# Clearing the gather ring earlier, storing the ranks from SyncE, and another order for the last tiles of layer one

## The edit

In the first hand-over, the store of the ranks into the side columns of `rows1` goes from GpSimd to SyncE, late in SyncE's loop over the tiles of layer zero, with a semaphore of its own. GpSimd no longer waits for the table's reload before it clears; it clears the spare part of the ring first and waits for the reload afterwards. The second of its two clears (4096 elements in each partition) goes to VectorE, whose own clear grows from 4096 to 8192 elements. At the end of layer one, TensorE does `project(27)` behind `total(31)` instead of ahead of it, and ScalarE does the square root and normalization of tiles 30 and 31 one step earlier, ahead of `query2(28)` and `turned(29)`. SyncE's order of stores in layer one is as before.

```diff
@@ a_gpsimd
             pool.wait_ge(s["ranked"], 2)
-            side = rows1.rearrange("(t p two) w -> p t two w", p=P, two=2)[:, :, 0:1, 2 * D:ROW]
-            pool.dma_start(side.rearrange("p t a o -> p t (a o)"), listf[:, :, :]).then_inc(s["tab_in"], 16)
@@ make_table
             pool.dma_start(tabw[:, 0:T, :], table.rearrange("(t p) n -> p t n", p=P)).then_inc(s["tab_in"], 16)
-            pool.wait_ge(s["tab_in"], 32)
@@ clear
             pool.wait_ge(s["agg_done"], T)
-            pool.memset(adj8[:, T - SPARED:T, :, :].rearrange("p t c i -> p (t c i)").bitcast(F32), 0.0)
-            pool.memset(carve(CLEAR, CLEAR), 0.0).then_inc(s["cleared"], 1)
+            pool.memset(adj8[:, T - SPARED:T, :, :].rearrange("p t c i -> p (t c i)").bitcast(F32), 0.0).then_inc(s["cleared"], 1)
+            pool.wait_ge(s["tab_in"], 16)
+            pool.wait_ge(s["side_out"], 16)
             pool.wait_ge(s["cleared"], 2)
             for u in range(2):
                 pool.wait_ge(st_out[u], 32 * (T // 2))
@@ a_sync
+            def side_ranks():
+                sp.wait_ge(s["ranked"], 2)
+                side = rows1.rearrange("(t p two) w -> p t two w", p=P, two=2)[:, :, 0:1, 2 * D:ROW]
+                sp.dma_start(side.rearrange("p t a o -> p t (a o)"), listf[:, :, :]).then_inc(s["side_out"], 16)
...
             for a in range(T + 2):
+                if a == LISTED + 3:
+                    side_ranks()
@@ a_vector
-            dve.memset(carve(0, CLEAR), 0.0).then_inc(s["cleared"], 1)
+            dve.memset(carve(0, 2 * CLEAR), 0.0).then_inc(s["cleared"], 1)
@@ first_layer, tensor
-                    if t >= 4:
+                    if 4 <= t != T - 1:
                         project(t - 4)
                     if t + 1 < T:
                         ask(t + 1)
                     if t < T:
                         total(t)
+                    if t == T - 1:
+                        project(t - 4)
                     if 3 <= t < T + 3:
                         turn(t - 3)
@@ first_layer, scalar
-                    if t % 2 and 3 <= t <= T + 1:
-                        root(t - 3)
-                        normalize(t - 3)
-                        normalize(t - 2)
+                    if t % 2 and 3 <= t < T or t == T:
+                        last = t - 2 if t == T else t - 3
+                        root(last)
+                        normalize(last)
+                        normalize(last + 1)
                     if t >= 4:
                         query2(t - 4)
                     if 3 <= t < T + 3:
                         turned(t - 3)
@@ first_layer, vector
-                dve.wait_ge(s["tab_in"], 32)
+                dve.wait_ge(s["tab_in"], 16)
+                dve.wait_ge(s["side_out"], 16)
```

More of the change, by code:

```diff
@@ L1647, in _ @@
                     pool.sem_inc(u3["mask_in"], 16 * SPARED)
-                    pool.wait_ge(s["tab_in"], 16)
+                    pool.wait_ge(s["side_out"], 16)
                     meet(pool, 1)
```

## What the kernel has to compute

```python
def L0(x, adj):                       # mean over neighbours, two linear maps
    mask = (adj > 0).astype(x.dtype)
    agg = mask @ x / jnp.maximum(jnp.sum(mask, 1, keepdims=True), 1.0)
    cat = jnp.concatenate([x @ W_self + b_self, agg @ W_nb + b_nb], -1)
    return jax.nn.relu(cat @ W_comb + b_comb)

def L1(x, adj):                       # 8 heads, hard maximum over the neighbours
    Q, K, V = heads(x @ WQ.T), heads(x @ WK.T), heads(x @ WV.T)
    attn = softmax(where(adj > 0, Q @ K.T * SCALING + (Q @ we.T + be), -inf))
    hard = (attn == attn.max(-1, keepdims=True)) / 8
    return hard @ V

def L2(x, adj):                       # one head, softmax over the neighbours
    return softmax(where(adj == 0, -inf, (x @ Wq.T) @ (x @ Wk.T).T / 16)) @ (x @ Wv.T) @ Wo.T + bo

def L3(x, adj):
    s = adj @ x[:, 0]
    return jax.nn.relu(x @ w_self.T + s[:, None] * jnp.sum(w_neigh, 1)[None, :])

x = layernorm(x + L0(x, adj)); x = layernorm(x + L1(x, adj))
x = layernorm(x + L2(x, adj)); x = layernorm(x + L3(x, adj))
```

## The kernel as it stood

| what | value |
|---|---|
| time, median of 3 runs | 1046.01 us (1043.44 to 1046.23) |
| the profiled execution | 1049.03 us, span 1047.2 us |
| busy PE / DVE / ACT / POOL | 801.8 / 692.3 / 338.7 / 435.6 us |
| gathers of layer one: POOL L1136 out of `rows` | x133 and x42, mean 1004 ns each |
| idle time before them | 43.4 us (40.3 of it issue) and 12.8 us (12.5 of it issue) |
| gathers of layer two: POOL L1136 out of `x` | x143, mean 1050 ns; idle before them 69.4 us (42.4 of it issue) |
| GpSimd's store of the ranks, L310 | start 369.60 us, 1.72 us; the first table scatter starts at 371.63 us |
| last pair of layer one: RECIPROCAL L1351 | start 680.23 us, 0.17 us |
| last pair of layer one: square root L1282 | start 683.21 us, 0.20 us |

### Its profile

How to read it: one execution, slowest core, us unless ns; L and a number is a source line. 1 busy time by engine, 2 the same in 40 slices (tenths; PEclk the granted TensorE clock), 3 DMA queues, 4 the chain that set the end, 5 groups by cost and what they waited for, 6 DMA issues and landing times. The chain is left out here.

```text
span 1047.2 us, 14762 instructions
## 1 busy us (share of the span) xinstructions
PE 801.8 (77%) x4416; PEld 530.0 (51%) x4416; DVE 692.3 (66%) x2178; ACT 338.7 (32%) x938; POOL 435.6 (42%) x436
## 2 busy tenths in 40 slices
PE   6979999999999997227787889845666677643884
PEld 5735555555555453116665667624444445432763
DVE  4687778888888833367888899804654556741475
ACT  0513333234332343000112223324443444421375
POOL 1400000000000066777777777257777777730000
PEclk9989999999999998559899999967888988986987
DMA  8666787867873132556888989543479644415012
GB/s 282 68 71 114 120 136 119 135 129 126 128 128 87 62 114 90 152 168 197 243 267 270 279 296 299 171 144 115 120 140 178 162 133 151 137 50 183 1 66 95
DMA packets 77950, 155.15 MB, mean 148 GB/s; under 512 B 13041, under 2 KB 41715, under 8 KB 77872
## 3 DMA queue, kind: packets, MB, share of 16 engines
q0 software_dynamic: 31200, 95.35, 43.8%
q1 hardware_dynamic: 46672, 58.87, 16.3%
HBM read 184.28 MB, written 34.77 MB: 209 GB/s over the span
## 5 line engine op out<-in xcount | busy, mean ns | idle before, releaser
L495 PE MATMUL ps<-s_region,s_adj 128*128 128x512 f16 x1024 | 244.2, 382 | 0.0
L1136 POOL DMA_INDIRECT s_region<-x,s_region x143 | 150.2, 1050 | 69.4 <-issue 42.4
L495 PEld LDWEIGHTS ps<-s_region,s_adj 128*128 128x128 fp8e4 x1024 | 98.4, 98 | 115.3 <-issue 20.4
L1490 PE MATMUL ps<-s_region,s_cf 128*128 128x256 f32 x350 | 104.0, 457 | 63.5 <-ACT s_region L1522 63.5
L1136 POOL DMA_INDIRECT s_region<-rows,s_region x133 | 133.6, 1004 | 43.4 <-issue 40.3
L1548 DVE CUSTOM_DVE_ANT_0 ps<-s_region 128x256 f32<-128x256 f32 x175 | 69.0, 457 | 104.3 <-DMA s_region<-x,s_region 103.9
L293 POOL DMA_DIRECT2D s_adj<-in_adj_tiles x32 | 17.4, 543 | 263.2 <-PE ps L422 233.5
L1490 PEld LDWEIGHTS ps<-s_region,s_cf 128*128 128x128 f32 x350 | 75.9, 228 | 90.3 <-ACT s_region L1522 62.7
L1522 ACT ACTIVATE s_region<-s_region 128x256 f32<-128x256 f32 x175 | 73.3, 496 | 1.0
L1226 PE MATMUL ps<-s_region,s_cf 128*128 128x256 f32 x266 | 68.6, 412 | 0.0
L1334 DVE TENSOR_TENSOR s_region<-s_region,ps 128x1280 f32<-128x1280 f32 (+8 forms) x24 | 39.1, 1631 | 39.0 <-DMA s_region<-rows,s_region 36.8
(11 more groups left out here) (243 smaller groups left out, 1588.3 us busy)
## 6 DMA issues: line engine op xcount, KB each, us to landing
s_adj<-in_adj_tiles POOLq DMA_DIRECT2D x38, 512.0 KB, 8.7
rows<-s_region SPq DMA_DIRECT2D x32, 264.0 KB, 2.5
s_region<-in_xx SPq DMA_DIRECT2D x32, 256.0 KB, 5.5
rows<-s_region SPq DMA_DIRECT2D x32, 256.0 KB, 3.2
s_region<-yst SPq DMA_DIRECT2D x4, 1032.0 KB, 9.2
s_adj<-in_xT SPq DMA_DIRECT2D x4, 1024.0 KB, 9.2
x<-s_comb SPq DMA_DIRECT2D x32, 128.0 KB, 4.2
q<-s_weights SPq DMA_DIRECT2D x32, 128.0 KB, 4.5
```

The costliest lines, as they stand in the source:

```text
L495: mm = pe.matmul(BANK_A[a % 2], adj8[:, a, c, :], xp[:, c, :], start=(c == 0), stop=(c == T - 1))
L1136: pool.indirect_dma_start(out=out_ap, out_offset=None, in_=src, in_offset=bass.IndirectOffsetOnAxis(ap=idx, axis=0), bounds_check=last, oo ...
L1490: mm = pe.matmul(bank, ident, block[:, k, :], start=(k == 0), stop=(k == CAPS[t]))
```

## On the chip

The changed kernel takes 1036.63 us (median of 6 runs, 1033.94 to 1039.07). The kernel before takes 1045.88 us (median of 6 runs, 1043.44 to 1048.63). The median gain is 9.25 us.

The account below looks back on a forecast made before the run. GpSimd's issue of gathers was taken to bound the stages behind both hand-overs; gains of 6.8 + 0.9 = 7.7 us, rounded down to 7.5 us, gave 1038.5 us, range 1035.5 to 1041.5 us.

Parts of the forecast that it names:

- The stage is bound by GpSimd's issue of gathers, so an earlier start carries through: Layers one and two: idle time between gathers is nearly all issue, so an earlier first gather carries through almost whole.
- The last row store becomes the wait that ends last: First hand-over: after the change GpSimd's wait for the last stores of layer-zero rows ends last, SyncE's next load issuing at 423.85.
- The size of this term, 6.8 us: First hand-over: layer one's first gather starts near 424.7 instead of 431.49, with up to 1.02 us of issue, 6.8 us earlier.
- VectorE's doubled clear: First hand-over: takes about 6.9 us from 411.95, ending near 418.9; holding back GpSimd's descriptors was a slower-kernel risk, slower 0.02.
- the two clears didn't take turns: First hand-over: if GpSimd's and VectorE's clears had to take turns, GpSimd's would end near 424.1 instead of by 421.5.
- The store of the ranks: First hand-over: with this store off GpSimd, the clear can start 2 us earlier and the table lands between 419.5 and 421.5.
- The end of layer one, 0.9 us: Second hand-over: pair ends near 684.1 instead of 685.44, last x store issues near 685.0; layer two's first gather gains 0.9 us.
- The sum: Both hand-overs: 6.8 + 0.9 = 7.7 us, rounded down to 7.5 us for small losses.

Follow-up runs that it names:

- first part alone: The change with TensorE and ScalarE keeping the old order in layer one: 1037.45 us against 1045.45 us for the kernel before, ratio 0.9916.

## Looking back

### Why the prediction was right in direction and near in size, and where it was off

The main cause of the gain is that GpSimd's first gather of layer one no longer waits for the clears behind the table's reload. Before, the table landed at 421.54 us, 5.22 and 3.77 us of clear and 1.02 us of issue followed, and the gather started 11.33 us after the last row store had been issued. After the change GpSimd clears while the table is still on its way, VectorE does the second clear, and the gather starts 3.41 us after that issue, which is 7.92 us less. The kernel with the part of the change at this hand-over alone took 1037.45 us against 1045.45 us. The place of GpSimd's clear counts most: with it put back behind the reload the distance was 6.44 us, with the second clear put back on GpSimd 4.95 us, and with the store of the ranks put back there 3.62 us. These losses need not add up to 7.92 us, since the waits overlap.

- **The stage is bound by GpSimd's issue of gathers, so an earlier start carries through.** Right for layer one: from the first gather to the last pair's reciprocal both kernels take the same 248.7 us, and six variants of them 248.3 to 248.7 us. From layer two's first gather to the end the two take 358.65 and 358.33 us, but the six variants 355.4 to 358.8 us, so there the carry-through of 1.6 us is seen only as far as layer two's first score, which follows the reciprocal by 27.16 us instead of 28.86. With the part at the end of layer one alone the time was 1043.69 us against 1045.45 us, and the interval of that ratio, 0.9973 to 1.0005, takes in 1.
- **The last row store becomes the wait that ends last.** Right, and shown. With GpSimd's clear left out the distance stayed at 3.42 us while GpSimd's idle time grew from 2.97 to 8.35 us.
- **The size of this term, 6.8 us.** Too small by 1.1 us. The prediction put the gather about 4.5 us behind the issue of the last row store: 3.69 us for the landing, as before, and 0.85 us of issue. The landing took 3.31 us and the gather started 0.10 us after it. The 1.02 us of issue were read from a row in which the gather followed GpSimd's own clear. They go with that clear: 0.97 and 1.05 us were measured in the two trials in which a clear ended last, and 0.10 to 0.11 us behind SyncE's next load wherever the row store did.
- **VectorE's doubled clear.** It took 6.88 us where 6.9 was foreseen, and the two clears didn't take turns, which the prediction had allowed for: GpSimd's took 5.24 us beside it and 5.22 us without it, and VectorE's took 6.88 us with GpSimd's left out as well. The Trainium skill (SBUF — State Buffer, Who interferes with whom) says that a VectorE instruction with at most one SBUF input, outside the two-port modes, doesn't contend with GpSimd; the trace agrees.
- **The store of the ranks.** The prediction let the table land up to 2 us sooner once this store had left GpSimd, and let the row store bind. The binding wait was right and the 2 us were not: from VectorE's copy of the ranks to the issue of the reload it took 45.71 us before, 45.62 us with the store put back on GpSimd, and 44.64 us with the change, so the reload came 1.0 us sooner. With the store put back the gather's distance was 3.62 us instead of 3.41, so 0.2 us of the 2 us were gain.
- **The end of layer one, 0.9 us.** The mechanism held, the size was wrong: it gave 1.64 us. That TensorE's move of `project(27)` behind `total(31)` holds back the last pair was right. With TensorE's old order beside ScalarE's new one the distance from the reciprocal to layer two's first gather was 5.97 us instead of 6.68, and with TensorE's new order alone 9.04 us instead of 8.32. So ScalarE's earlier pair is worth 8.32 - 5.97 = 2.35 us and TensorE's move takes 0.71 us back. The mis-sized steps are the square root, put 1.7 us after the reciprocal and measured at 1.12 us, and the last x store, put 4.8 us after it and measured at 4.02 us. ScalarE's `query2(28)`, which makes the q row that SyncE stores ahead of the last x row, came 0.6 us sooner than reckoned, and SyncE's two stores followed at once. The last q store ended 14.10 us after the reciprocal instead of 13.13, so 1.0 us later where 1.5 us were foreseen, and layer two's first score waited for a gather and not for it.
- **The sum.** 6.8 + 0.9 = 7.7 us against 7.92 + 1.64 = 9.56 us by the traces and 9.25 us by the medians (1045.88 and 1036.63 us). Both errors went the same way, and the forecast of 1038.5 us was 1.9 us too high.

Two things stay open. The first is why GpSimd's first scatter, with the ranks' store gone from GpSimd, started 1.88 us after the end of VectorE's copy of the ranks, when that store had started 0.36 us after the same copy. The second is why the row store landed in 3.30 to 3.32 us in the five kernels (the change and four trials) in which the table landed 0.2 to 0.4 us behind the store's issue, in 3.51 us when the table landed 1.2 us behind it, and in 3.69 and 4.00 us when it landed 1.4 and 1.7 us behind. That the two transfers disturb each other fits these numbers, but no run separated them.

### What to carry to other kernels

When independent waits meet in front of a stage, write down when each ends: the gain of removing the last is the distance to the next, and work that is moved ahead of it counts only up to there (of the second clear's 3.8 us only 1.5 counted, and of the ranks' 2.0 us only 0.2, as half of them never reached the table's reload). Read the delay between a wait and its follower from a row in which the same kind of wait ended. A reordering that is meant to help must be looked at engine by engine: one half of the move at the end of layer one gave 2.35 us and the other took 0.71 us back.

### What the runs showed of the hardware that had not been expected

- A GpSimd DMA that followed GpSimd's own clear started 0.97 to 1.05 us after the clear's end. One that followed a landed store started 0.10 or 0.11 us behind SyncE's instruction that had waited for the same store.
- A small VectorE instruction was stretched beside a GpSimd clear. The same `tensor_scalar` over 480 elements took 0.47 us with the change, with and without GpSimd's clear, and 5.50 us in the kernel before (the row below). It took 5.57 us with GpSimd's clear put back behind the reload, and 3.77 us beside a clear of 3.53 us. The Trainium skill (SBUF — State Buffer, Who interferes with whom) calls the port pair that VectorE's two-port modes share with GpSimd an exclusive lock held for the whole instruction; these rows agree, since VectorE ended 0.26 to 0.27 us after the clear each time. Who started first did not decide it: VectorE's row starts 0.02 and 0.09 us ahead of the clear of 5.22 us in the first two, and 0.03 us behind the clear in the third. It cost nothing here.

```profile
421.52 5.50 DVE L1320 TENSOR_SCALAR s_listf<-s_region,s_beb 128x480 f32<-128x480 f32 x1 [6.09 <-DMA s_region<-table]
```

- VectorE cleared 8192 elements a partition in 6.88 us and 4096 in 3.47 us, 0.84 and 0.85 ns an element.
- Executions of the same code differ by some microseconds before any part of the change acts: the last row store was issued at 414.96 us with the whole change and at 419.72 us with its first part alone, which is the same code up to there. The granted TensorE clock goes with it. From 60 to 100 us it was 1.00 of full speed, which is the 2.4 GHz level, in the two traces in which that store was issued at 414.96 and 414.81 us, and 0.89 to 0.95 on average in the six in which it was issued at 417.07 to 420.16 us. From 76 to 80 us it was 1.00 with the change and 0.50, which is the 1.2 GHz level, in the kernel before. In both, TensorE had just waited 3.0 us for ScalarE, so that wait alone doesn't explain the difference.
